# Folding omega into the key and query weights: one head at a time on two row tiles, into two PSUM banks

**Profiler page.** The page is one execution under the profiler, slowest core; times in us unless marked ns, Lnnn a source line. Parts: engine busy times, 40 slices in busy tenths (PEclk is TensorE's granted clock), DMA queues, the critical chain, the costliest instruction groups (busy, mean ns, idle before and its releaser), DMA issues.

```text
span 145.1 us, 2788 instructions; the slowest of 8 cores (143.1 to 145.1 us)
## 1 busy us (share of the span) xinstructions
PE 136.0 (94%) x1047; PEld 105.8 (73%) x1047; DVE 100.9 (70%) x185; ACT 69.1 (48%) x125; POOL 65.9 (45%) x83
## 2 busy tenths in 40 slices
PE   6597899999999899999999989999999999999892
PEld 6586577657688688887778766678787787877671
DVE  1536979998556559699999859877675564755533
ACT  4044676966582748476764836433331331331120
POOL 6100186999600008999999996604303123030000
DMA  3698993000000000014246589400000000000002
GB/s 93 195 291 229 307 303 115 2 0 0 5 0 5 0 0 0 8 9 37 48 89 159 125 186 123 100 5 0 0 5 0 0 5 0 0 0 0 5 0 72
DMA packets 9500, 9.13 MB, mean 63 GB/s; under 512 B 1136, under 2 KB 7952, under 8 KB 9488
## 3 DMA queue, kind: packets, MB, share of 16 engines
q1 hardware_dynamic: 9488, 8.97, 25.2%
HBM read 8.69 MB, written 0.28 MB: 62 GB/s over the span
## 4 chain that ended last, share of the span: by engine, by line
PE 40%; POOL 6%; DVE 4%; ACT 3%; issue 2%; POOLq 0%; DVEq 0%
PE psum L1381 6%; PE psum L1150 6%; PE psum L1440 6%; PE psum L1433 6%; POOL k_sums L586 6%; PE psum L1151 5%; PE psum L1152 5%; PE psum L1416 2%; PE psum L1231 1%; ACT phi L665 1%; PE psum L1225 1%; PE psum L1227 1%; PE psum L1226 1%; ACT k_t L761 1%; DVE x_out L1136 1%
## 5 line engine op out<-in xcount | busy, mean ns | idle before, releaser
L596 POOL TENSOR_TENSOR hid_w<-hid,expert_w 128x512 f32<-128x512 f32 x12 | 16.0, 1339 | 29.8 <-DVE hid L1078 17.6
L1042 DVE TENSOR_TENSOR masked<-psum,causal 128x1024 f32<-128x1024 f32 x8 | 9.8, 1225 | 9.0 <-PE psum L1381 9.0
L778 ACT ACTIVATE hid_high<-hid_w 128x512 fp32r<-128x512 f32 x12 | 7.6, 630 | 13.1 <-POOL hid_w L596 11.1
L497 POOL CAST w_high<-w_raw 128x512 fp32r<-128x512 f32 x9 | 5.5, 612 | 15.9 <-DVE pick L982 15.9
L499 POOL TENSOR_TENSOR w_low<-w_raw,w_high 128x512 fp32r<-128x512 f32 x9 | 11.6, 1292 | 0.7
L890 DVE SCALAR_TENSOR_TENSOR arg<-half_norm,psum 128x512 f32<-128x512 f32 x16 | 11.0, 686 | 1.1
L1078 DVE TENSOR_TENSOR hid<-psum,silu 128x512 f32<-128x512 f32 x12 | 8.1, 684 | 4.9 <-ACT silu L697 3.6
L665 ACT ACTIVATE phi<-arg 128x512 f32<-128x512 f32 x16 | 9.9, 628 | 3.1 <-DVE arg L890 3.1
L697 ACT ACTIVATE silu<-psum 128x512 f32<-128x512 f32 x12 | 7.1, 598 | 8.8 <-PE psum L1152 8.1
L555 POOL TENSOR_TENSOR phi_sum<-phi_sum,phi 128x512 f32<-128x512 f32 x8 | 10.2, 1291 | 1.9 <-ACT phi L665 1.9
L880 DVE TENSOR_REDUCE half_norm<-sq 128x8 f32<-128x512 f32 x16 | 10.8, 677 | 0.3 <-ACT sq L655 0.2
(11 more groups left out here) (187 smaller groups left out, 345.7 us busy)
## 6 DMA issues: line engine op xcount, KB each, us to landing
w_raw<-w SPq DMA_DIRECT2D x3, 768.0 KB, 11.3
expert_w<-gate_rows SPq DMA_DIRECT2D x8, 256.0 KB, 10.0
expert_w<-gate_rows SPq DMA_DIRECT2D x8, 128.0 KB, 10.1
wk_rows<-wk SPq DMA_DIRECT2D x2, 256.0 KB, 4.9
wq_rows<-wq SPq DMA_DIRECT2D x1, 512.0 KB, 6.3
wq_raw<-wq_t SPq DMA_DIRECT2D x2, 256.0 KB, 8.0
wv_full<-wv_t SPq DMA_DIRECT2D x2, 256.0 KB, 8.1
wo_raw<-wo_t SPq DMA_DIRECT2D x1, 448.0 KB, 12.8
```

Source lines behind the costliest of these rows:

```text
L596: nc.gpsimd.tensor_tensor(hid_w[:, n % 2, :], hid[:, n % 2, :], expert_w[:, n, :], ALU.mult).then_inc(weighted, 1)
```

**Timings so far.**

- time, median of 3 runs: 148.29 us (147.21 to 148.35)
- the profiled execution's own time: 146.88 us
- its span, slowest core: 145.1 us
- TensorE matmul (PE) busy: 136.0 us, 94%
- VectorE (DVE) busy: 100.9 us, 70%
- ScalarE (ACT) busy: 69.1 us, 48%
- GpSimd (POOL) busy: 65.9 us, 45%

**Task.**

```python
xn = layernorm(x)                                   # x: 4 x 1024 x 128
q, k, v = (heads(xn @ w.T) for w in (wq, wk, wv))   # 16 heads of 64
phi(t) = exp(t @ omega.T - 0.5 * sum(t * t)) / 8    # omega: 64 x 64
out = phi(q) @ cumsum(phi(k) * v) / (phi(q) . cumsum(phi(k)) + 1e-6)
y1 = out @ wo.T + bo
y2 = sum over the 2 best of 8 experts of  gate * ((silu(xn @ W1) * (xn @ W3)) @ W2)
result = x + y1 + y2
```

**Change tried.**

`fold` multiplied each pair of heads (128 rows) by a 128x128 matrix with omega twice on its diagonal, four products of 128 columns for a half. It now multiplies each head (64 rows, one of the two row tiles of TensorE) by omega alone, eight products of 64 columns; the even heads go to one bank, the odd heads to the next. `order` has a product `fold_odd` behind each `fold`, four more in all. The readers (`take_fold`, `fold_lower`) take both banks in one instruction and put the heads back in order.

```diff
-        order = [("wk", 0), ("x", 0), ("fold", 0)]
+        order = [("wk", 0), ("x", 0), ("fold", 0), ("fold_odd", 0)]
...
                 if unit == FOLD_K_UNIT:
-                    order += [("wk", 1), ("fold", 1)]
+                    order += [("wk", 1), ("fold", 1), ("fold_odd", 1)]
...
                 if step == FOLD_Q_STEP:
-                    order.append(("fold", HALVES + half))
+                    order += [("fold", HALVES + half), ("fold_odd", HALVES + half)]
...
                 "fold": lambda: (fold_low, i + 1),
+                "fold_odd": lambda: (fold_low, i + 1),
...
+        def folded_in(f):
+            banks = bank_of(("fold", f)), bank_of(("fold_odd", f))
+            assert banks[1] == banks[0] + 1
+            return psum[:, banks[0]:banks[1] + 1, 0:HALF // 2].rearrange("p h (i n) -> p h i n", n=HEAD)
+
+        def by_heads(part):
+            return part.rearrange("p (i h n) -> p h i n", h=2, n=HEAD)
...
-                nc.scalar.activation(high_part[:, at], psum[:, bank_of(("fold", f)), :], ACT.Copy).then_inc(fold_high, 1)
+                nc.scalar.activation(by_heads(high_part[:, at]), folded_in(f), ACT.Copy).then_inc(fold_high, 1)
...
-                nc.vector.tensor_tensor(low_part[:, at], psum[:, bank_of(("fold", f)), :], high_part[:, at].bitcast(F32),
+                nc.vector.tensor_tensor(by_heads(low_part[:, at]), folded_in(f), by_heads(high_part[:, at].bitcast(F32)),
                                         ALU.subtract).then_inc(fold_low, 1)
...
-                bank = take_bank(("fold", f))
+                banks = take_bank(("fold", f)), take_bank(("fold_odd", f))
...
                 for i in range(PAIRS_IN_HALF):
-                    last = mm(bank[:, i * P:(i + 1) * P], rows[:, half * PAIRS_IN_HALF + i, :], omega_d[:, :], start=True, stop=True)
+                    for h, bank in enumerate(banks):
+                        of_head = slice(h * HEAD, (h + 1) * HEAD)
+                        last = mm(bank[:, i * HEAD:(i + 1) * HEAD], rows[of_head, half * PAIRS_IN_HALF + i, :], omega_d[of_head, of_head],
+                                  start=True, stop=True)
                 last.then_inc(folded, 1)
```

**Estimate beforehand.** The prediction took TensorE to bound the kernel from about 25 us on. It summed 2.5 (stall, net) + 0.8 (ring at the start) - 0.6 (folds) = +2.7, giving 151.0 us, range 149.4 to 152.3.

**Effect.** The kernel now needs 4.0% more time.

The changed kernel takes 154.21 us (153.61 to 154.75), the kernel before 148.32 us in the same series (147.21 to 148.49): a ratio of 1.040, 95% interval 1.035 to 1.045. It is slower by 5.9 us. The profiled execution took 154.20 us with a span of 152.4 us, on core 3.

What follows compares the result with a forecast made beforehand.

Steps and rivals of the forecast that it cites:

- a stall of 3.4 us: Ahead of `up(1)`, the second expert product: TensorE waits until `hidden(0)` has read bank 4, 82.1 - 78.7 = 3.4 us.
- I put the net at +2.5: Around `up(1)`: the 3.4 us stall less the waits that vanish behind it, +2.5 us net.
- the waits that vanish behind it: Behind the stall: 0.40 us for GpSimd's last sum, and an estimated half microsecond more around `up(3)` and `down(0)`, vanish.
- I take 0.5 off the first and 0.1 off each of the others: The four folds, 1.92 us for the first and about 1.05 for each later one, get shorter by these amounts in us.
- a gain of 0.6: The part of the four folds' shortening that reaches the path, about 0.6 us, entered in the sum as -0.6.
- The prediction's doubt, that the weight loads double: At the folds: weight loads double in number, so less is taken off than the halving that is possible at best.
- The tighter ring at the start: `raw(2)` waits for `exponents(0)`, to 17.07 instead of 15.78; counted as +0.8 us, and something again at `raw(5)`.

**Why the kernel got slower, and where the prediction held.**

**The main cause is a bank that moved.** The four places that the odd heads take in the list of ring products shift product `g`, the second half of the first expert product, from bank 6 to bank 4. The second expert product is written to banks 3 and 4, so it must wait until VectorE has read `g` (its first `hid`, the gated hidden values). TensorE stands for 3.41 us. With the ring's banks renumbered, so that `g` and every product behind the folds had their old banks again and all else stayed changed, this wait was gone and the kernel took 149.33 us instead of 154.21: 4.9 of the 5.9 us.

**Forecast right: direction, mechanism, length of the stall.** The prediction said slower, by a stall of 3.4 us ahead of the second expert product, read from the start of that product and the end of the first `hid` before. The trace shows 3.41 us.

**The step that failed first: "I put the net at +2.5" for the stall.** It took the stall less the waits that vanish behind it. Those were sized about right: from the second expert product to the first attention scores, a core that kept its clock takes 13.7 us where it took 14.4, so 0.7 came back, and the net on such a core is 2.7. What the sum left out is the clock. On five of eight cores the matmuls behind the stall run 0.42 us apart instead of 0.23 for some 3 us, which costs 1.4 to 1.6 us on each. With useless products in the gap, the stall stayed, no core lost the clock behind it and the kernel took 152.05 us. So the stall costs 3.4 + 1.6 - 0.7 = 4.3 us by the trace of a core that lost the clock, 4.9 by the times. The Trainium skill, page "TensorE: Matmul & The Clock Gate", section "HAM oscillation — how this bites in real kernels", says that a wait between stretches of matmuls can make the chip throttle TensorE again; the trace agrees, on five of eight cores, with 1.4 to 1.6 us.

**The second step that failed: "I take 0.5 off the first and 0.1 off each of the others" for the folds.** None got shorter. The first took 1.97 us (before 1.92), the others 1.11 (before 1.05). With the ring's banks reordered, the kernel took 149.33 us with the 64-row fold and 147.9 with the 128-row fold: instead of a gain of 0.6 it costs 1.4. Most of that is clock again: on cores that enter the fold at the low level, the products behind it stay at that level longer. On eight such cores with the 128-row fold (before, and in the changed ring) the last slow product ended 2.2 to 4.6 us after the fold's start, on ten with the 64-row fold 4.6 to 10.9 us. With a longer warm-up, so that every core enters the fold at the upper level, the two folds are 0.5 us apart (148.07 and 147.59). Why the 64-row fold keeps the low level longer is not shown. The prediction's doubt, that the weight loads double, pointed the right way but was given too small a weight. The Trainium skill, page "TensorEngine Tiling (Array Packing)", section "Theoretical Speedup", gives up to a factor of two for a contraction of 64 rows; this fold shows none.

**The tighter ring at the start: about as said.** The prediction counted 0.8 us for the wait of the third raw product on the first exponents. The wait is in the trace, 1.26 us, and 0.55 at the sixth, there of the weight load alone. The times don't show what it costs: with the fold of before and the four added places, banks reordered, the kernel took 147.9 us, like the one before (147.87, of runs from 145.2 to 149.4). The cores do. On those that were at the upper level from the first fold on and stayed there, the stretch from that fold to the first expert product took 66.7 us before, 67.4 with the tighter ring alone and 67.8 with the 64-row fold as well: the ring costs 0.7.

Added up by the times, it is 4.9 for the moved banks, 1.4 for the 64-row products and nothing seen for the ring: 6.3, against the 147.87 us of before in that series, or 5.9 against the 148.32 of the first. On the fastest core of a run, which keeps its clock, the span goes from 142.7 us before to 143.4 with the ring, 144.0 with the 64-row products as well and 146.7 with the moved banks too (in two of four runs; in the others no core was below 148.1): 0.7 + 0.6 + 2.7 = 4.0. There two of the prediction's three terms, +0.8 and +2.5, come out within 0.2, and the folds' -0.6 has the wrong sign; the rest of the 5.9 falls on the slower cores, which in the trace are those that ran at the low clock at the start, behind the stall, or at both. So the measured time lies above the predicted range, which ended at 152.3, for the two costs of the clock and the sign of the folds. Still argued and not tried: what makes the 0.5 us that stay at the upper level. The trace offers idles of 0.17 to 0.36 us right ahead of the folds' weight loads in core 3, which the whole fold did not have in the trace of before, and a later start behind the fold: the next matmul 1.03 us after the start of the third fold, before 0.81.

**What to carry to other kernels.**

Adding a product to a ring of buffers moves every later product; where later stages use fixed numbers of the same buffers, work out anew which product each of them waits for, and renumber the ring so that the old pairs stay. Count a stall on TensorE as its length and, where the trace shows it, the low clock behind it, and look in the trace of a smaller product at the start how soon the clock comes up behind it. A product with half the rows and half the columns need not be shorter: here eight of them took 1.11 us where four whole ones took 1.05.

**What the runs showed of the hardware that was not expected.**

- **Row tiles at 64 columns gain nothing here.** Sixteen instructions with 64 weight rows, 128 weight columns and 64 moving columns take 1.11 us, 69 ns each; sixteen of the scores, alike but with 128 moving columns, take 1.16 us. With 64 weight columns and 64 moving ones (the product of keys' features and values) 96 take 3.5 us, 36 ns each. In all three lines two tiles take turns, two row tiles in the first two and two column tiles in the third. So half the moving columns at 128 weight columns saved 3 ns of 72; whether the weight columns set the time was not isolated. The first line is from the timeline of after, the second from its groups of instructions (count | busy us, mean ns | idle before):

```profile
100.46 1.16 PE L1394 MATMUL psum<-q_t,k_t 64*128 64x128 f32 x16
```

```profile
L1289 PE MATMUL psum<-v_own,phi 128*64 128x64 f32 x96 | 3.5, 225 | 0.4 <-ACT state L691 0.4
```

- **The same stall takes the clock on some cores only.** After the 3.4 us of idle, cores 1, 2, 3, 6 and 7 fell to the low level, cores 0, 4 and 5 did not, in one execution of one program. With the fold of before in the changed ring and the same stall all eight fell; with 0.74 us of idle in its place none did.
- **Behind the 64-row fold the clock came up later.** On cores 0 and 4 of the changed kernel `fold(0)` and `fold(1)` both took 1.97 us, with TensorE busy nearly all the time between them; cores 2 and 3 had the upper level at `fold(1)` (1.11 us) after the same 1.97. In the kernel before every core had it there (1.06 us).
